# A cross-attention and mixture-of-experts kernel: the forward transform folded about half a step, and the order of batches 0 and 2 at the start

## The edit

The token transform is folded about half a step: the host hands x, ctx and wo with every second block of 128 rows reversed, and four 128x128 matrices take the place of two 128x128 and two 128x256 ones. Both folds give two sums and two differences of the folded halves, on GpSimd with two more operations, on VectorE with four operations over 512 elements. On TensorE ctx_wo(0) goes between front(1) and inverse(0). VectorE forms the first half of batch 0's products before fold_x(1). Loads, statistics and norms of x for batches 2 and 3 move ahead by one step of the batch loop, and cross_spectrum(0) stands ahead of the second load of w1.

```diff
             load_residual(1)
+            load_x(2)
             sp.wait_ge(s_blank, 2)
...
+            load_x(3)
             for b in range(B - 1):
                 if b + 2 < B:
-                    load_x(b + 2)
                     load_ctx(b + 2)
...
             def fold_ctx(b):                                   # GpSimd
-                step(nc.gpsimd.tensor_tensor(fct[:, :, :], c[:, 0:2, :], c[:, 2:4, :], ALU.add))
-                nc.gpsimd.tensor_tensor(fc[:, 2:4, :], c[:, 0:2, :], c[:, 2:4, :], ALU.subtract)
-                nc.gpsimd.tensor_tensor(fc[:, 0, :], fct[:, 0, :], fct[:, 1, :], ALU.add)
-                step(nc.gpsimd.tensor_tensor(fc[:, 1, :], fct[:, 0, :], fct[:, 1, :], ALU.subtract))
+                for op, total, difference in ((ALU.subtract, SUM_ODD, DIF_ODD), (ALU.add, SUM_EVEN, DIF_EVEN)):
+                    step(nc.gpsimd.tensor_tensor(fct[:, :, :], c[:, 0:2, :], c[:, 2:4, :], op))
+                    nc.gpsimd.tensor_tensor(fc[:, total, :], fct[:, 0, :], fct[:, 1, :], ALU.add)
+                    step(nc.gpsimd.tensor_tensor(fc[:, difference, :], fct[:, 0, :], fct[:, 1, :], ALU.subtract))
...
             fold_ctx(1)                                        # GpSimd
+            pool.wait_ge(s_cst, 16)
+            cross_spectrum(0)
             load_w1(1)
...
-            cross_spectrum(0)
+            rsqrt(2, mv, vare, rstd, nmr, s_mv, s_rstd, s_xn)
             for b in range(B):
                 if b + 2 < B:
-                    rsqrt(b + 2, mv, vare, rstd, nmr, s_mv, s_rstd, s_xn)
+                    if b == 0:
+                        rsqrt(3, mv, vare, rstd, nmr, s_mv, s_rstd, s_xn)
...
+            copy_ctx_wo(0)                                     # ScalarE
             evens_copy(0)
+            norm_x(2)
             exp_top(0)
...
-                if b + 2 < B:
-                    norm_x(b + 2)
+                if b == 0:
+                    norm_x(3)
...
+            def fold(dst, a, done, n):                         # VectorE, of x and of ctx
+                v.tensor_tensor(folding[:, 0:2, :], a[:, 0:2, :], a[:, 2:4, :], ALU.add)
+                step(v.tensor_tensor(folding[:, 2:4, :], a[:, 0:2, :], a[:, 2:4, :], ALU.subtract))
+                v.tensor_tensor(dst[:, SUM_EVEN:SUM_ODD + 1, :], folding[:, 0:4:2, :], folding[:, 1:4:2, :], ALU.add)
+                v.tensor_tensor(dst[:, DIF_EVEN:DIF_ODD + 1, :], folding[:, 0:4:2, :], folding[:, 1:4:2, :],
+                                ALU.subtract).then_inc(done, 1)
+                dve.wait_ge(done, n)
...
             stats_x(1)                                         # VectorE
+            products(0, (0,))
             fold_x(1)
-            products(0)
+            products(0, (1,))
+            stats_x(2)
...
-                if b + 2 < B:
-                    stats_x(b + 2)
+                if b == 0:
+                    stats_x(3)
...
                         bank = take_bank(use_of["front", b, 2 * src + c])   # TensorE
-                        mm(quarters[:, :, 0, :], f[:, 0, w], const("F_AA"), start=True, stop=True)
-                        mm(quarters[:, :, 1, :], f[:, 1, w], const("F_AB"), start=True, stop=True)
-                        for k in range(2):
-                            last = mm(bank[:, 2 * P:4 * P], f[:, 2 + k, w],
-                                      const("F_B")[:, k * D:(k + 1) * D], start=(k == 0), stop=(k == 1))
+                        for k, (part, matrix) in enumerate(SPECTRUM):
+                            last = mm(bank[:, k * P:(k + 1) * P], f[:, part, w], const(matrix), start=True, stop=True)
...
-            inverse(0, (0,))
-            pe.wait_ge(s_b1t, 1)
-            inverse(0, (1,))
             pe.wait_ge(s_wvo, 32)
+            ctx_wo(0)
+            inverse(0)
```

More of the change, by code:

```diff
@@ L43 @@
 _at = 0
-for _name, _n in [("F_AA", P), ("F_AB", P), ("F_B", 2 * D), ("G_RE", D), ("G_IE", D), ("G_RO", D), ("G_IO", D),
+for _name, _n in [("F_EVEN_RE", P), ("F_EVEN_IM", P), ("F_ODD_RE", P), ("F_ODD_IM", P), ("G_RE", D), ("G_IE", D), ("G_RO", D), ("G_IO", D),
                   ("IDENT", P), ("BLOCK", P), ("TRI", P), ("ONES", P), ("IOTA16", DH), ("LAG0", 1), ("NOTDC", 1),
@@ L49, with xattn_ffn_kernel @@
 NCONST = _at
-def xattn_ffn_kernel(nc, x, ctx_in, wq, wk, wv, wo, w1, b1, w2, b2, wr, br, consts, out):
+SUM_EVEN, SUM_ODD, DIF_EVEN, DIF_ODD = range(4)
+SPECTRUM = [(SUM_EVEN, "F_EVEN_RE"), (DIF_EVEN, "F_EVEN_IM"), (DIF_ODD, "F_ODD_RE"), (SUM_ODD, "F_ODD_IM")]
+def xattn_ffn_kernel(nc, x, x_mirrored, ctx_mirrored, wq, wk, wv, wo, w1, b1, w2, b2, wr, br, consts, out):
     with ExitStack() as stack:
@@ L284, in load_x @@
                     sp.wait_ge(s_fx, b - 1)
-                sp.dma_start(xn[:, b % 2, :, :], x[b].rearrange("(i p) d -> p i d", p=P)).then_inc(s_xin[b % 2], 16)
+                sp.dma_start(xn[:, b % 2, :, :], x_mirrored[b].rearrange("(i p) d -> p i d", p=P)).then_inc(s_xin[b % 2], 16)
             def load_residual(b):
@@ L296, in load_ctx @@
                     sp.wait_ge(s_cwo, 2 * (b - 1))
-                sp.dma_start(cs[:, b % 2, :, :], ctx_in[b].rearrange("(i p) d -> p i d", p=P)).then_inc(s_cin[b % 2], 16)
+                sp.dma_start(cs[:, b % 2, :, :], ctx_mirrored[b].rearrange("(i p) d -> p i d", p=P)).then_inc(s_cin[b % 2], 16)
             fwd = COLS["G_RE"][0]
@@ L432, in _ @@
             nc.gpsimd.memset(sofar[:, 0, :], 0.0).then_inc(s_blank, 1)
-            pool.wait_ge(s_cst, 16)
-            cross_spectrum(0)
+            rsqrt(2, mv, vare, rstd, nmr, s_mv, s_rstd, s_xn)
             for b in range(B):
@@ L664, in _ @@
                     nc_act(gamhi[:, :], gam[:, :], ACT.Copy).then_inc(s_gamhi, 1)
-                if b < B - 1:
+                if 0 < b < B - 1:
                     copy_ctx_wo(b)
@@ L735, in moments @@
                 last.then_inc(done, 1)
+            folding = corr[:, :, :].rearrange("p c (i d) -> p (c i) d", i=2)
+            def fold(dst, a, done, n):
[5 more added lines that the diff above has]
+                dve.wait_ge(done, n)
             def fold_ctx_early(b):
@@ L742, in fold_ctx_early @@
                     dve.wait_ge(s_dfull, use_of["front", b - 1, 1] + 1)
[L743 to L747, removed]
+                fold(fc, cs[:, b % 2, :, :], s_fc, b + 1)
             def stats_x(b):
@@ L756, in fold_x @@
                     dve.wait_ge(s_dfull, use_of["front", b - 1, 3] + 1)
[L757 to L761, removed]
+                fold(fx, xn[:, b % 2, :, :], s_fx, b + 1)
             def split_w2(k):
@@ L767, in split_w2, with products @@
                                 ALU.subtract).then_inc(s_w2, 1)
-            def products(b):
-                for eo in range(2):
+            def products(b, eos=range(2)):
+                for eo in eos:
                     dve.wait_ge(s_kq, 4 * b + 2 * eo + 2)
@@ L1179, in front @@
                         w = slice(c * P, (c + 1) * P)
-                        quarters = bank[:, 0:2 * P].rearrange("p (r h n) -> p r h n", r=2, h=2)
-                        mm(quarters[:, :, 0, :], f[:, 0, w], const("F_AA"), start=True, stop=True)
-                        mm(quarters[:, :, 1, :], f[:, 1, w], const("F_AB"), start=True, stop=True)
-                        for k in range(2):
-                            last = mm(bank[:, 2 * P:4 * P], f[:, 2 + k, w],
-                                      const("F_B")[:, k * D:(k + 1) * D], start=(k == 0), stop=(k == 1))
+                        for k, (part, matrix) in enumerate(SPECTRUM):
+                            last = mm(bank[:, k * P:(k + 1) * P], f[:, part, w], const(matrix), start=True, stop=True)
                         last.then_inc(s_dfull, 1)
@@ L1217, in inverse @@
                     pe.wait_ge(s_mtc, b)
+                else:
+                    pe.wait_ge(s_cwoc, DC)
                 for c in cs_:
@@ L1226, in ctx_wo @@
             def ctx_wo(b):
-                pe.wait_ge(s_corr, 2 * b + 2)
+                if b:
+                    pe.wait_ge(s_corr, 2 * b + 2)
                 for c in range(DC):
+                    if b == 0 and c == 1:
+                        pe.wait_ge(s_b1t, 1)
                     for half in range(2):
@@ L1336, in _ @@
                     transpose_xhat(b - 1)
-                ctx_wo(b)
-                if b:
+                    ctx_wo(b)
                     logits(b - 1)
@@ L1442, in put, with half_wave @@
         c[:, lo:hi] = a
-    t = np.arange(P)[:, None]
-    half = np.arange(P // 2)[None, :]
     def wave(t, k):
         return 2 * np.pi * ((t * k) % L) / L
[L1448 to L1454, removed]
+    def half_wave(t, k):
+        return np.pi * (((2 * t + 1) * k) % (2 * L)) / L
+    t = np.arange(P)[:, None]
+    even, odd = 2 * np.arange(P)[None, :], 2 * np.arange(P)[None, :] + 1
+    put("F_EVEN_RE", np.cos(half_wave(t, even)))
+    im = -np.sin(half_wave(t, even))
+    im[:, 0] = np.sin(half_wave(t[:, 0], L // 2))
+    put("F_EVEN_IM", im)
```

(12 more changed lines are left out.)

## The program it belongs to

```python
def xattn(queries, keys, values, wq, wk, wv, wo):          # keys = values = ctx
    Q, K, V = ((a @ w).reshape(B, L, H, Dh).transpose(0, 2, 3, 1) for a, w in ...)
    corr = irfft(rfft(Q) * conj(rfft(K)), n=L)             # along the 512 tokens
    top_vals, top_idx = top_k(corr, 6)
    w = softmax(top_vals)
    out = sum(w[i] * V rolled by top_idx[i] within the 16 channels)
    return out @ wo

x = x + xattn(layernorm(x), ctx, ctx, wq, wk, wv, wo)
x = x + ffn(layernorm(x), w1, b1, w2, b2, wr, br)          # 4 experts, top 2, gelu
```

## Baseline

| | |
|---|---|
| time, median of 3 runs (lowest to highest) | 369.79 us (369.58 to 369.82) |
| profiled execution, its own time | 369.89 us |
| its span in the profile | 367.9 us |
| mean granted TensorE clock | 0.986 |
| busy: TensorE matmul / VectorE / ScalarE / GpSimd | 344.8 / 252.2 / 217.7 / 167.1 us |
| chain that ended last, by engine | PE 68%, VectorE 10%, issue 6%, DMA 5%, GpSimd 4%, ScalarE 4% |

### Profiler output for the unedited kernel

One profiled execution on the slowest core, in us unless ns is written; L12 is line 12 of the kernel. 1 busy time (PEld: TensorE's weight loads), 2 busy tenths in 40 slices (PEclk: granted clock), 3 DMA queues, 4 the chain that ended last, 5 costly groups with the idle time before them and its releaser, 6 DMA issues.

```text
span 367.9 us, 8183 instructions
## 1 busy us (share of the span) xinstructions
PE 344.8 (94%) x2463; PEld 321.1 (87%) x2464; DVE 252.2 (69%) x657; ACT 217.7 (59%) x438; POOL 167.1 (45%) x216
## 2 busy tenths in 40 slices
PE   8899999999989999999989999999999999999660
PEld 7788688778779689999979999999999999999660
DVE  4565698779799878989965666656665665478530
ACT  1432666555426459999397667866686667856220
POOL 3490611746817147187555532454235523454331
PEclk9999999999999999999999999999999999999896
DMA  8962354345423553162353213331233113312200
GB/s 272 385 212 96 115 200 145 117 143 184 133 86 134 141 175 118 52 183 75 41 107 59 46 17 54 58 54 19 38 52 58 29 14 41 45 19 27 26 2 0
DMA packets 25819, 34.69 MB, mean 94 GB/s; under 512 B 2976, under 2 KB 22336, under 8 KB 25792
## 3 DMA queue, kind: packets, MB, share of 16 engines
q0 software_dynamic: 7664, 12.67, 17.0%
q1 hardware_dynamic: 13776, 17.48, 15.0%
q10 hardware_dynamic: 4352, 4.20, 4.0%
HBM read 22.17 MB, written 12.56 MB: 94 GB/s over the span
## 4 chain that ended last, share of the span: by engine, by line
PE 68%; DVE 10%; issue 6%; DMA 5%; POOL 4%; ACT 4%; DVEq 1%; SPq 1%; ACTq 0%; POOLq 0%
PE banks L1209 8%; PE banks L1399 7%; PE banks L1400 7%; PE banks L1401 7%; PE banks L1381 7%; PE banks L1382 7%; PE banks L1383 7%; PE banks L1184 3%; PE banks L1232 3%; PE banks L1378 2%; PE banks L1379 2%; ACT hidden L623 2%; PE banks L1357 2%; DVE w1lo L1004 1%; POOL rows_by_expert L418 1%
## 5 line engine op out<-in xcount | busy, mean ns | idle before, releaser
L1399 PE MATMUL banks<-w2hi,hidden_hi 128*128 x280 | 78.8, 282 | 1.5 <-DVE hidden_lo L991 1.2
L1400 PE MATMUL banks<-w2lo,hidden_hi 128*128 x280 | 79.1, 283 | 0.0
L1401 PE MATMUL banks<-w2hi,hidden_lo 128*128 x280 | 79.1, 282 | 0.0
L1381 PE MATMUL banks<-xhat_hi,w1hi 128*128 128x256 f32 x256 | 73.8, 288 | 1.5 <-DVE w1lo L1004 0.8
L991 DVE TENSOR_TENSOR hidden_lo<-hidden,hidden_hi 128x512 fp32r<-128x512 f32 (+1 forms) x76 | 48.3, 653 | 39.1 <-ACT hidden_hi L610 38.9
L1382 PE MATMUL banks<-xhat_lo,w1hi 128*128 128x256 f32 x256 | 72.4, 283 | 0.0
L1383 PE MATMUL banks<-xhat_hi,w1lo 128*128 128x256 f32 x256 | 72.4, 283 | 0.0
L455 POOL TENSOR_TENSOR y_gated<-y_shifted,gates_tile 128x256 f32<-128x256 f32 x35 | 32.4, 925 | 85.3 <-DVE y_shifted L1013 79.6
L464 POOL DMA_INDIRECT out<-y_gated,tokens_tile x35 | 56.6, 1616 | 16.3 <-issue 16.3
L623 ACT ACTIVATE hidden<-banks,b_tile 128x256 f32<-128x256 f32 x128 | 53.3, 467 | 17.2 <-PE banks L1383 10.5
L1399 PEld LDWEIGHTS banks<-w2hi,hidden_hi 128*128 128x128 f32 x280 | 53.2, 190 | 1.9 <-issue 1.9
(11 more groups left out here) (218 smaller groups left out, 650.1 us busy)
## 6 DMA issues: line engine op xcount, KB each, us to landing
rows_in<-rows_by_expert SPq DMA_DIRECT2D x16, 261.0 KB, 3.6
w1raw<-in_L_ffn_w POOLq DMA_DIRECT2D x4, 1024.0 KB, 6.2
w_stage<-in_L_ffn_w ACTq DMA_DIRECT2D x16, 256.0 KB, 2.8
x_ring<-in_x SPq DMA_DIRECT2D x4, 512.0 KB, 5.6
ctx_ring<-in_ctx SPq DMA_DIRECT2D x4, 512.0 KB, 4.7
residual_ring<-in_x SPq DMA_DIRECT2D x4, 512.0 KB, 7.3
out<-residual_ring SPq DMA_DIRECT2D x4, 512.0 KB, 2.6
rows_by_expert<-blank_row SPq DMA_DIRECT2D x6, 261.0 KB, 4.5
```

The lines of the kernel that those rows point to most:

```text
L1381: mm(dst, w1hi[:, r, c, w], xhi[:, r, c, :], start=(c == 0), stop=False)
L1399: mm(dst, hh, whi, start=(h == 0), stop=False)
L1400: mm(dst, hh, wlo, start=False, stop=False)
L1401: last = mm(dst, hl, whi, start=False, stop=(h == HC - 1))
```

## Timing with the edit

Change in run time: +1.4%.

| | before | after |
|---|---|---|
| median of 4 runs (lowest to highest) | 369.75 us (369.58 to 369.82) | 375.06 us (373.18 to 376.81) |
| ratio, 95% interval | | 1.0143 (1.0092 to 1.0194) |
| profiled execution, its own time | 369.89 us | 375.51 us |
| its span; mean granted TensorE clock | 367.9 us; 0.986 | 373.3 us; 0.977 |
| busy TensorE / VectorE / ScalarE / GpSimd | 344.8 / 252.2 / 217.7 / 167.1 us | 341.9 / 258.8 / 217.7 / 172.2 us |

The kernel became 5.3 us slower, where 1.3 us faster was forecast. Of the 7.0 us that the smaller matrices save, TensorE's busy time shows only 2.9.

The account below looks back on a forecast made before the run. TensorE was taken to bound the first 105 us; of 7.0 us saved, 6.1 on the path, longer folds and waits left 1.2 to 1.3: 369.8 - 1.3 = 368.5 us, range 366.2 to 370.3.

Parts of the forecast that it names:

- The matmul saving: TensorE's transform: 0.44 us less in each of sixteen banks, 7.0 us in all, 6.1 us of it on the path.
- VectorE's fold of batch 0's x: Ahead of the first x matmul: four wide operations instead of two wide and two narrow, estimated 0.4 us longer.
- GpSimd's fold of batch 1's context: Two more narrow operations, 1.17 us each; ends near 23.5 us instead of 21.4, so TensorE waits 1.6 us.
- The inverse of batch 0: With ctx-wo (3.5 us) ahead of it, inverse(0) ends near 34.2 us instead of 31.66.
- Value-wo of batch 0: Waits for batch 1's products on VectorE; starts at 43.2 us instead of 42.02, with TensorE idle 2.1 us.
- Value-wo and the transform of batch 3 (front(3)): TensorE after its waits: no clock loss is mentioned; front(3) is counted as shorter by 1.75 us.
- Front(3): Batch 3's transform starts at 77.9 us instead of 77.4, after a 5.1 us context load and 6.1 us fold.
- ctx-wo of batch 1: On TensorE after value-wo(0): ends near 66.7 us, with 1.75 us saved in front(2); batch 3's context load waits for it.
- The rest: After front(3), which hands on a gain of 1.2 to 1.3 us, everything shifts as one; expert tiles untouched.
- The strongest way to the other side: Both folds another 1.5 us slower each under contention: front(3) near 80.5 us, kernel 371.0 us; no chance of its own given.

## Looking back

### Why the prediction was wrong

The main cause: the change makes TensorE wait in two places, and behind both waits the matmuls ran at half the clock for a while. In the first place, ctx-wo of batch 0 was moved ahead of the inverse, so the chain of VectorE that begins at the inverse ends later, and value-wo waits 2.2 us for it. In the second, GpSimd's fold of the context has two operations more, and the transform of batch 3 waits 3.0 us for it (that of batch 1 waits 1.5). The waits of TensorE in the first 140 us sum to 13.6 us, where they were 5.8, and the slow matmuls cost another 3.4 in the trace; the matmul time saved is 7.0. With ctx-wo of batch 0 alone put back behind the next projection the kernel took 372.2 us, 0.7% over before, where the change is 1.4% over. With GpSimd's fold alone cut to as many operations as before (its two sums left out) it took 372.4 us, 0.9% over; this gain alone is not clear of the noise. With both it took 369.8 us, ratio 1.0006 (0.9989 to 1.0023): the loss is gone. Each also costs without the other: the old transform in the new order took 372.4 us (0.9% over), the new transform in the old order 377.3 us (2.3% over).

The prediction counted both waits, but had both chains behind them too short, and it put the low clock at nothing. The steps, one by one:

- The matmul saving, forecast at 7.0 us, 6.1 of it on the path: right as work, too high as time. A bank's four products take 0.87 us instead of 1.31, and four banks should then take 3.5 us; the transform of batch 1 (front(1)) took 4.0 and that of batch 2 3.75. With two banks in turn, and ScalarE's copy (0.6 us) before a bank is free again, the third bank began 0.2 to 0.3 us late. The other 0.25 us of front(1) come with its new wait: with the shorter fold it had none and took 3.76.
- VectorE's fold of batch 0's x, forecast 0.4 us longer: right, TensorE starts on x at 13.2 instead of 12.8 us.
- GpSimd's fold of batch 1's context, forecast to end near 23.5 us with 1.6 us of waiting: right, 23.6 and 1.5.
- The inverse of batch 0, forecast to end near 34.2 us: it ended at 35.97. This step failed. Ctx-wo writes the two banks that the inverse writes, so with the new order the inverse waits until ScalarE has copied ctx-wo out: 0.8 us that the prediction put at nothing. Front(1) itself, 0.5 us longer than counted, is the next largest part.
- Value-wo of batch 0, forecast to start at 43.2 us after 2.1 us of waiting: the wait was right (2.2), its place was not: 45.06 us, from the end of the inverse. With the old transform and the change's order value-wo started at 45.07 us: this term is the order's own. Before the change it had started at 42.02.
- Value-wo and the transform of batch 3 (front(3)) were taken to run at the clock of before, with nothing said of it: failed, and with the inverse and the fold of batch 3 one of the three steps that missed. After the wait the granted clock was 0.50 (1.2 GHz) and value-wo took 5.2 us instead of 3.5; after the 3.0 us before front(3) it was 0.50 again and front took 5.46 us instead of 3.75. Together 3.4 us of this trace. With idle matmuls filling the two waits both stretches ran at the full clock in the one trace, value-wo in 3.5 us and front(3) in 3.75. The median of that kernel, 373.3 us, is 1.7 us lower, but its interval overlaps that of the change, so how much of the 3.4 us is loss of time is not shown.
- Front(3), forecast to start at 77.9 us after a fold of 6.1 us: it started at 83.2 after a fold of 7.1 (76.05 to 83.1 us). This step failed. The fold took 4.6 us before (72.75 to 77.36), and two narrow operations at the 1.17 us that the prediction itself gives for batch 1 make it 6.9; it added only 1.5. What was slow beside VectorE, which folds batch 3's x in that stretch: GpSimd's wide operations took 1.6 us instead of 1.26 alone, two of the narrow ones 1.05 and 1.15 instead of 0.72. The rest of the delay, 4.2 us, is the sum of the points above: ctx-wo of batch 1 was to end at 66.7 us and ended at 70.9. Of that, 0.3 us is a slip in the sum: 67.5 before, 1.2 later and 1.75 shorter, is 67.0.
- The rest was to shift as one: nearly. Of 5.8 us at the projection of batch 3, 4.9 arrive at the expert matmul that waits for the ranks of the tokens (133.0 and 137.9 us) and 5.4 at the end.
- The strongest way to the other side, both folds slowed by each other by 1.5 us each, was set at 371.0 us. The direction came true, the mechanism only in part: GpSimd's fold of batch 3 took 1 us more than counted, and neither the wait of the inverse nor the clock was in it.

On the contention of the two engines the Trainium skill, page "SBUF — State Buffer", section "Who interferes with whom", says that a VectorE instruction with two SBUF inputs contends with a GpSimd instruction that reads SBUF. The traces agree: one of VectorE's fold operations over 512 elements took 1.76 us next to GpSimd's, 0.69 alone, and GpSimd's took the times above.

The moved norms, the split products and the earlier cross spectrum were priced at nothing. Together they are worth about 5 us once the new fold is there: the kernel with the transform and these took 372.2 us, the one with the transform alone 377.3. Without them the inverse of batch 0 ends 1.8 us later, because the cross spectrum does, and GpSimd does batch 3's rsqrt (1.9 us) directly before the context fold, which then starts at 74.9 us instead of 72.1; front(3) falls into the low clock. They also have a cost: with the shorter fold, and with the idle matmuls, front(2) waits 1.2 us for ScalarE, which has the norm of batch 3's x ahead of its copies.

What stays open: why the kernel with both costs taken away is not faster than before. It starts the projection of batch 3 1.8 us earlier. By then it has 2.0 us more of waits for the fold of x, 1.1 for the cross spectrum and 1.4 for VectorE's count of the chosen experts. At the end its trace is 0.7 us shorter than that of before, and its median is not shorter at all; no run separates the expert part's own scatter from a cause.

### What to carry to other kernels

Work taken from the bound engine is worth its length only if what feeds it does not get longer. Price the preparation of each operand on the engine that does it, with the rate it has while its neighbour is busy. Before moving a block forward on the bound engine, follow what is now behind it: here a chain of 9 us through VectorE starts at the inverse, and the block that used to cover it was moved ahead of it. And a new wait of 2 to 3 us can cost nearly as much again, in matmuls at half the clock.

### What the runs showed of the hardware

- The clock fell to 1.2 GHz behind waits of TensorE of 2.2 us (the changed kernel, and the one with the old transform in its order, where value-wo took 5.2 and 5.4 us instead of 3.5) and of 3.0 us (front(3), 5.46 instead of 3.75). It did not fall behind a wait of the same 2.2 us in the kernel without the two sums: its granted clock was 1.00 from 42 to 48 us. So the length of the wait alone does not tell, and the loss of 1.7 us is a risk and not a constant. The runs of the changed kernel fit this: the fastest (373.2 us) has a mean clock of 0.986, the slowest (376.8 us) of 0.970. The kernel before spread by 0.24 us in the same four rounds, but by 2.5 us in 13 and in 10 later ones.
- Behind the waits for the first folds it is the same. In the kernel with the transform alone the clock was down already in the first transform and projection, behind waits of 1.7 and 2.6 us; windows of its trace:

```profile
14.00:16.00 2.00, 2.00 (x13) 0.62 1.06 401
16.00:18.00 2.00, 2.00 (x6) 0.53 0.97 324
```

The changed kernel has waits of 1.6 and 2.6 us there and kept 1.00. Of the six kernels with the new fold, all with the wait of 2.6 us, three fell to about 0.50 (that one, the one with ctx-wo put back and the one with idle matmuls) and three kept 1.00. It cost the path little there: front(1) starts at 23.9 us with the transform alone and at 23.6 in the other two, as in the changed kernel, where it has to wait for GpSimd's fold.
